# Reordering VectorE and ScalarE in the main stage of a state-space block: GpSimd's subtractions beside operations that read PSUM, and the first cap one step earlier

## The chip, the cores and the metric

The kernel runs on one core of one Trainium2 chip. The metric is device time in microseconds; the kernel before takes 1289.13 us, the median of 3 runs (1289.0 to 1291.75). A difference of about 0.2% is what such a measurement can tell from none.

## The reference

There are 32 sequences (batches) of 512 tokens with 256 features. `_L0_attn_ref` is a state-space block with a hidden width of 512, `_L0_ffn_ref` a projection with a quantised weight whose scale needs a maximum over all batches. Layer norms stand in front of both, and both results are added to what comes in.

```python
x = _lin(x, w1)
x = _depthwise_conv(x, conv_w, conv_b)
x = jax.nn.silu(x)
x_delta = jax.nn.softplus(_lin(x, dl_w, dl_b))
A_t = _lin(x, A_w, A_b)
A_bar = jnp.exp(-x_delta * A_t)
B_x = _lin(x, B_w, B_b)
A_cum = jnp.cumprod(A_bar, axis=1)
h = jnp.cumsum(B_x * A_cum, axis=1)
ssm_out = _lin(h, C_w, C_b) + _lin(x, D_w, D_b)
x_res = jax.nn.silu(_lin(ssm_out, w2))
z = ssm_out * x_res
out = ssm_out + _lin(z, w3)
```

## The kernel before

Features lie on the partitions and the 512 tokens of a batch along the free axis. The hidden width of 512 makes four tiles of 128 x 512, j = 0 to 3 (HD = 4); the 256 features make two, c or m = 0 and 1 (CD = 2). Each operand of a matmul is split in two fp32r parts, hi (a copy by ScalarE) and lo (the difference, by VectorE or GpSimd), and each product is three matmuls for each tile of 128 inputs.

The main stage is a software pipeline over steps t = 0 to 35. In step t, batch t gets its front (w1, convolution, silu), batch t - 1 its hidden tiles (dl, A and B products, the scans), batch t - 2 its output (C and D products, gate, mix, residual), batch t - 3 its statistics; the running extrema take in batch t - 4. `run_steps` (L246) writes steps 0 to 3 out, then loops. Every engine has its own `step(t, u)` with an order written by hand, and engines meet through counting semaphores alone, so each engine is a queue: an instruction that waits holds up all behind it. A last stage after the main stage clips and projects all batches (clip L1254 on VectorE, `split_lo` L1381 on GpSimd).

For one hidden tile j of a batch n the path is:
- TensorE: `hidden_product` (L408 to 410), with DL, A and B, into hidden_banks.
- ScalarE `exp_u` (L645): PSUM to softp. VectorE `cap` (L961): softp bounded from above, SBUF to SBUF. ScalarE `ln_1p` (L651). VectorE `delta_of` (L969, reads PSUM and softp), `delta_A` (L978, reads PSUM and delta), `decay_sum` (L986, a scan with delta as both inputs).
- ScalarE `decay` (L657). VectorE `gated_B` (L998, reads PSUM and cumul), `hidden_state` (L1006, a scan with gated as both inputs).
- ScalarE `hidden_hi` (L665), GpSimd `hidden_lo` (L1334, the subtraction h_lo; it waits for hidden_hi), TensorE `state_product` (L485 to 487), whose part m = 0 waits tile by tile for h_hi and h_lo.

softp, delta, cumul, gated and hsum have two tiles each (j % 2). Around this path, VectorE also does `x_stats` (L892) and `x_aggregate` (L905) of a coming batch, `x1_stats` (L1092) and `x1_aggregate` (L1102), `xn_lo_of` (L1034, two SBUF inputs), `split_s` (L1014), `extrema` (L1021 and 1022), `transpose_x` (L1042), `gated_ssm` (L1072), the taps of the convolution (L1048, 1055, which read PSUM), `x_lo_of` (L1062, two SBUF inputs) and `add_residual` (L1083, reads PSUM). The order of a step is that of `front` (step 1 has `second_front`) and then of `step`. On GpSimd a step is `x_norm_of(t + 1)` (four instructions of 128 x 4, after x_aggregate), `hidden_lo(t - 2, 3)`, `x1_norm_of`, the two `z_lo_of`, `hidden_lo(t - 1, 0)`, `(1)` and `(2)`; x_norm_of of the next step stands behind the last.

On ScalarE `ssm_out` (L728) takes ssm_out from PSUM twice, as s_hi and as s_buf; `split_s(0)` waits for both. `normalise_x(n)` (L681) writes the four tiles of xn for batch n = t + 1. xn holds the transposed batch before it until xn_lo_of has read it:

```python
def normalise_x(n, r):
    act.wait_ge(g_xnorm, n - 1)
    wait(act, v_xnlo, CD * n)
```

`normalise_x1` (L749) writes the four tiles of x1n. Table loads (L842, L859) stand before silu_gate and after hidden_hi(1).

SP issues all loads, moves and stores. In a step it issues load_residual(t - 2), store_x1(t - 3), move_x(t + 1) and load_x(t + 3).

Of the kernel before, what the change touches and what calls it, by code (L numbers as in the profile page):

```python
# [54 lines left out]
def build(nc, x, w1T, w2T, w3T, dlT, AT, BT, CT, DT, ffn_w, columns, gamma_row, beta_row, out):  # L55
# [14 lines left out]
    with ExitStack() as ctx:  # L70
# [173 lines left out]
        def absent(n):  # L244

            return isinstance(n, int) and not 0 <= n < B  # L246
# [4 lines left out]
        def t_is(t, value):  # L251
            return isinstance(t, int) and t == value

        def last(n):

            return isinstance(n, int) and n == B - 1
# [142 lines left out]
        def _(pe):  # L399
# [63 lines left out]
            def skip_product(n, r, m):  # L463

                if absent(n):
                    return
                if first(n):
                    pe.wait_ge(w_rest["D"], 1)
                    pe.wait_ge(v_conv, CD * (n + 1) + m + 1)
                else:  # L470
                    pe.wait_ge(v_x1, 2 * (n - 1) + m + 1)
                product(mb[:, m, :], "D", m, xs_hi[:, r], xs_lo[:, r], last=False)
# [69 lines left out]
            def step(t, u):  # L542
                if first(t):
                    head(t)
                    return
                DL, A, B_ = 0, 1, 2
                hidden_product(t - 1, 1 - u, 0, DL)
                hidden_product(t - 1, 1 - u, 0, A)
                hidden_product(t - 1, 1 - u, 1, DL)
                if t_is(t, 1):  # L550
                    ffn_sum()
                hidden_product(t - 1, 1 - u, 1, A)
                hidden_product(t - 1, 1 - u, 0, B_)
                if t_is(t, 1):
                    transpose_x(t)
                skip_product(t - 2, u, 0)
                if absent(t - 1):
                    skip_product(t - 2, u, 1)
                state_product(t - 2, u, 0)
                if not absent(t - 1):  # L560
                    skip_product(t - 2, u, 1)
                hidden_product(t - 1, 1 - u, 2, DL)
                state_product(t - 2, u, 1)
                hidden_product(t - 1, 1 - u, 3, DL)
                hidden_product(t - 1, 1 - u, 2, A)
                if last(t - 2):
                    pe.wait_ge(v_gated, HD * B)
                    transposes(0)
                    transposes(1)
                gate_product(t - 2, 0)  # L570
                gate_product(t - 2, 1)
                hidden_product(t - 1, 1 - u, 1, B_)
                front_product(t, 0)
                front_product(t, 1)
                hidden_product(t - 1, 1 - u, 3, A)
                hidden_product(t - 1, 1 - u, 2, B_)
                hidden_product(t - 1, 1 - u, 3, B_)
                mix(t - 2, 0)
                mix(t - 2, 1)
# [53 lines left out]
        def _(act):  # L633
            act.preload_act_table_set(SILU_TABLE)

            def split_hi_of(name):
                act.wait_ge(d_w[name], 16)
                act.activation(w_hi[name][:, :, :], raw[name], ACT.Copy).then_inc(w_top[name], 1)

            def exp_u(n, j):  # L640

                if absent(n):
                    return
                act.wait_ge(p_dl, HD * n + j + 1)
                act.activation(softp[:, j % 2, :], hb[:, 3 * (j % 2), :], ACT.Exp, bias=col("dl_b", j)).then_inc(a_exp, 1)  # L645
# [157 lines left out]
            def step(t, u):  # L803
                if first(t):
                    head(t)
                    return
                exp_u(t - 1, 0)
                if t_is(t, 1):
                    split_hi_of("B")
                    normalise_early(1, range(TT // 2))  # L810
                    ln_1p(t - 1, 0)
                    normalise_early(1, range(TT // 2, TT))
                    exp_u(t - 1, 1)
                    xn_hi_of(t, u, 0)
                else:
                    xn_hi_of(t, u, 0)
                    ln_1p(t - 1, 0)
                    exp_u(t - 1, 1)
                hidden_hi(t - 2, u, 3)
                xn_hi_of(t, u, 1)  # L820
                ln_1p(t - 1, 1)
                ssm_out(t - 2, 0, True)
                ssm_out(t - 2, 0, False)
                normalise_x(t + 1, 1 - u)
                if t_is(t, 1):
                    split_hi_of("C")
                    split_hi_of("D")
                if last(t - 1):
                    normalise(0)
                    normalise(1)  # L830
                decay(t - 1, 0)
                exp_u(t - 1, 2)
                ssm_out(t - 2, 1, False)
                ssm_out(t - 2, 1, True)
                exp_u(t - 1, 3)
                decay(t - 1, 1)
                ln_1p(t - 1, 2)
                ln_1p(t - 1, 3)

                silu = not (absent(t) and absent(t - 2))  # L840
                if silu:
                    act.preload_act_table_set(SILU_TABLE)  # L842
                silu_gate(t - 2, 0)
                silu_gate(t - 2, 1)
                z_hi_of(t - 2, 0)
                centre_tap(t, 0)
                z_hi_of(t - 2, 1)
                centre_tap(t, 1)
                if t_is(t, 1):
                    split_hi_of("w2")  # L850
                    split_hi_of("w3")
                silu_x(t, 0)
                silu_x(t, 1)
                x_hi_of(t, u, 0)
                x_hi_of(t, u, 1)
                hidden_hi(t - 1, 1 - u, 0)
                hidden_hi(t - 1, 1 - u, 1)
                if silu and not last(t - 2):
                    act.preload_act_table_set(EXP_LN_TABLE)  # L859
                decay(t - 1, 2)  # L860
                normalise_x1(t - 3, 1 - u)
                decay(t - 1, 3)
                hidden_hi(t - 1, 1 - u, 2)
                if last(t - 2):
                    normalise(2)
                    normalise(3)
# [12 lines left out]
        def _(dve):  # L879
# [224 lines left out]

            def front(t, u):
                gated_B(t - 2, 3)
                x_aggregate(t + 1)
                cap(t - 1, 0)
                xn_lo_of(t, 0)
                hidden_state(t - 2, 3)  # L1110
                x1_stats(t - 3, 1 - u)
                delta_of(t - 1, 0)
                cap(t - 1, 1)
                xn_lo_of(t, 1)
                delta_A(t - 1, 0)
                x_stats(t + 2, u)
                delta_of(t - 1, 1)
                split_s(t - 2, 0)
                decay_sum(t - 1, 0)
                delta_A(t - 1, 1)  # L1120
                x1_aggregate(t - 3)
                decay_sum(t - 1, 1)

# [37 lines left out]
            def step(t, u):  # L1161
                if first(t):
                    head(t)
                    return
                if t_is(t, 1):
                    second_front(t, u)
                else:
                    front(t, u)
                gated_B(t - 1, 0)
                cap(t - 1, 2)  # L1170
                split_s(t - 2, 1)
                if last(t - 2):
                    evacuate(0)
                    evacuate(1)
                cap(t - 1, 3)
                if not last(t - 3):
                    extrema(t - 4)
                transpose_x(t + 1, 1 - u)
                hidden_state(t - 1, 0)
                delta_of(t - 1, 2)  # L1180
                gated_ssm(t - 2, 0)
                gated_ssm(t - 2, 1)
                gated_B(t - 1, 1)
                delta_A(t - 1, 2)
                left_tap(t, 0)
                left_tap(t, 1)
                right_tap(t, 0)
                right_tap(t, 1)
                delta_of(t - 1, 3)
                hidden_state(t - 1, 1)  # L1190
                x_lo_of(t, u, 0)
                x_lo_of(t, u, 1)
                decay_sum(t - 1, 2)
                if last(t - 2):
                    extrema(t - 3)
                add_residual(t - 2, u, 0)
                if last(t - 2):
                    reduce_running(0)
                delta_A(t - 1, 3)
                gated_B(t - 1, 2)  # L1200
                decay_sum(t - 1, 3)
                hidden_state(t - 1, 2)
                add_residual(t - 2, u, 1)

            def evacuate(s):

# [210 lines left out]
```

## Time and profile before

| | |
|---|---|
| median of 3 runs | 1289.13 us |
| the profiled execution, its time | 1288.4 us |
| its span (first to last instruction) | 1286.6 us |
| mean granted TensorE clock | 0.989 |
| busy, share of the span: TensorE, VectorE, ScalarE, GpSimd | 95%, 97%, 73%, 43% |
| TensorE's weight loads | 79% |
| DMA engines, mean busy share | 25.8% |

Busy shares are means over the whole span; the main stage lasts till about 1130 us, the last stage from there on. In rows of the timeline the first number is the start, the second the duration, both in us; "x2" or "x4" joins neighbours of one kind to one row. In brackets stands the engine's idle time before an instruction and what ended it.

### The profile page before, as it was taken

How to read it: one execution, taken by the hardware profiler on the slowest of the kernel's cores; microseconds unless marked ns; L12 is line 12 of the kernel's file. 1: busy time of each engine (PE TensorE's matmuls, PEld its weight loads, DVE VectorE, ACT ScalarE, POOL GpSimd, SP SyncE). 2: the span in 40 equal slices, each digit the busy share in tenths (PEclk: the TensorE clock that was granted, in tenths of full speed). 3: DMA queues.
4: the chain of work that ended last, by engine and by line, in shares of the span. 5: the costliest groups of instructions: out<-in, count | busy, mean ns of one | idle time of the engine just before them, and what ended most of it. 6: DMA issues, size and time to landing. Idle time of an engine off the chain costs nothing. (4 is left out here: it accounts for less than half of the span.)

```text
span 1286.6 us, 20188 instructions
## 1 busy us (share of the span) xinstructions
PE 1219.5 (95%) x6113; PEld 1016.3 (79%) x6113; DVE 1250.0 (97%) x2027; ACT 934.8 (73%) x1558; POOL 553.9 (43%) x529
## 2 busy tenths in 40 slices
PE   8899999999999999999999999999999999958776
PEld 6688888888888888888888888888888888747775
DVE  7999999999999999999999999999999999979998
ACT  6767777777777777777777777777777776657884
POOL 3534433434434443443344344344434433326666
PEclk9999999999999999999999999999999999988999
DMA  6112211112222212222121222222122111135874
GB/s 181 50 50 66 67 57 58 54 59 62 61 61 62 63 51 66 65 65 65 53 61 53 61 61 61 61 62 60 54 65 65 49 50 60 40 116 168 278 263 162
DMA packets 102438, 101.95 MB, mean 79 GB/s; under 512 B 12032, under 2 KB 93952, under 8 KB 102400
## 3 DMA queue, kind: packets, MB, share of 16 engines
q1 hardware_dynamic: 102400, 101.50, 25.8%
q8 instruction: 17, 0.28, 0.1%
q14 instruction: 21, 0.17, 0.0%
HBM read 53.09 MB, written 32.63 MB: 67 GB/s over the span
## 5 line engine op out<-in xcount | busy, mean ns | idle before, releaser
L1334 POOL TENSOR_TENSOR h_lo<-temps,h_hi 128x512 fp32r<-128x512 f32 x128 | 216.4, 1700 | 213.6 <-ACT h_hi L665 213.6
L1342 POOL TENSOR_TENSOR z_lo<-z_buf,z_hi 128x512 fp32r<-128x512 f32 x64 | 82.0, 1300 | 226.6 <-ACT z_hi L740 226.6
L986 DVE TENSOR_TENSOR_SCAN temps<-temps 128x512 f32<-128x512 f32 x128 | 165.6, 1293 | 0.0
L1006 DVE TENSOR_TENSOR_SCAN temps<-temps 128x512 f32<-128x512 f32 x128 | 154.9, 1210 | 0.0
L657 ACT ACTIVATE temps<-temps 128x512 f32<-128x512 f32 x128 | 80.6, 630 | 60.1 <-DVE temps L986 57.2
L651 ACT ACTIVATE temps<-temps 128x512 f32<-128x512 f32 x128 | 77.1, 627 | 64.0 <-DVE temps L961 64.0
L1320 POOL TENSOR_SCALAR x_tmp<-x_mv 128x4 f32<-128x4 f32 x32 | 27.4, 858 | 200.2 <-DVE x_mv L1102 200.2
L485 PE MATMUL misc_banks<-h_hi,C_hi 128*128 128x512 f32 x256 | 103.2, 403 | 7.4 <-POOL h_lo L1334 7.4
L408 PE MATMUL hidden_banks<-xs_hi,dl_hi 128*128 128x512 f32 x256 | 101.2, 396 | 6.5 <-DVE xs_lo L1062 4.6
L665 ACT ACTIVATE h_hi<-temps 128x512 fp32r<-128x512 f32 x128 | 77.0, 625 | 36.3 <-DVE temps L1006 36.3
L410 PE MATMUL hidden_banks<-xs_hi,dl_lo 128*128 128x512 f32 x256 | 101.7, 397 | 0.0
L410 PE MATMUL hidden_banks<-xs_hi,A_lo 128*128 128x512 f32 x256 | 101.5, 396 | 0.0
L409 PE MATMUL hidden_banks<-xs_lo,dl_hi 128*128 128x512 f32 x256 | 101.4, 396 | 0.0
L409 PE MATMUL hidden_banks<-xs_lo,A_hi 128*128 128x512 f32 x256 | 101.2, 395 | 0.0
L487 PE MATMUL misc_banks<-h_hi,C_lo 128*128 128x512 f32 x256 | 101.2, 395 | 0.0
L410 PE MATMUL hidden_banks<-xs_hi,B_lo 128*128 128x512 f32 x256 | 101.0, 395 | 0.0
L486 PE MATMUL misc_banks<-h_lo,C_hi 128*128 128x512 f32 x256 | 101.0, 394 | 0.0
L408 PE MATMUL hidden_banks<-xs_hi,A_hi 128*128 128x512 f32 x256 | 100.9, 394 | 0.0
L409 PE MATMUL hidden_banks<-xs_lo,B_hi 128*128 128x512 f32 x256 | 100.7, 393 | 0.0
L408 PE MATMUL hidden_banks<-xs_hi,B_hi 128*128 128x512 f32 x256 | 100.2, 391 | 0.0
L998 DVE SCALAR_TENSOR_TENSOR temps<-hidden_banks,cols,temps 128x512 f32<-128x512 f32 x128 | 94.4, 738 | 1.6 <-issue 0.6
L969 DVE SCALAR_TENSOR_TENSOR temps<-hidden_banks,cols,temps 128x512 f32<-128x512 f32 x128 | 93.4, 729 | 1.2 <-ACT temps L651 1.2
(216 smaller groups left out, 3839.9 us busy)
## 6 DMA issues: line engine op xcount, KB each, us to landing
x_in<-x SPq DMA_DIRECT2D x128, 128.0 KB, 2.6
x_res<-x SPq DMA_DIRECT2D x32, 512.0 KB, 3.3
x_scratch<-x SPq DMA_DIRECT2D x30, 516.0 KB, 2.7
xn<-x_in SPq DMA_DIRECT2D x480, 32.0 KB, 1.9
temps<-x_scratch SPq DMA_DIRECT2D x12, 516.0 KB, 4.5
out<-temps SPq DMA_DIRECT2D x12, 512.0 KB, 3.2
out<-x SPq DMA_DIRECT2D x6, 512.0 KB, 3.1
runs<-x_scratch SPq DMA_DIRECT2D x4, 516.0 KB, 4.2
```

The source lines that it names most:

```text
L408: pe.matmul(bank, hi, x_hi[:, k, :], start=(k == 0), stop=False)
L409: pe.matmul(bank, hi, x_lo[:, k, :], start=False, stop=False)
L410: done = pe.matmul(bank, lo, x_hi[:, k, :], start=False, stop=(last and k == kt - 1))
L485: pe.matmul(mb[:, m, :], hi, h_hi[:, r, k, :], start=False, stop=False)
L486: pe.matmul(mb[:, m, :], hi, h_lo[:, r, k, :], start=False, stop=False)
L487: done = pe.matmul(mb[:, m, :], lo, h_hi[:, r, k, :], start=False, stop=(k == HD - 1))
L969: dve.scalar_tensor_tensor(out=delta[:, j % 2, :], in0=hb[:, 3 * (j % 2), :], scalar=col("dl_b", j), in1=softp[:, j % 2, :], op0=ALU.add, ...
L986: dve.tensor_tensor_scan(out=cumul[:, j % 2, :], data0=delta[:, j % 2, :], data1=delta[:, j % 2, :], initial=0.0, op0=ALU.add, op1=ALU.byp ...
L998: dve.scalar_tensor_tensor(out=gated[:, j % 2, :], in0=hb[:, 3 * (j % 2) + 2, :], scalar=col("B_b", j), in1=cumul[:, j % 2, :], op0=ALU.ad ...
L1006: dve.tensor_tensor_scan(out=hsum[:, j % 2, :], data0=gated[:, j % 2, :], data1=gated[:, j % 2, :], initial=0.0, op0=ALU.add, op1=ALU.bypa ...
L1334: pool.tensor_tensor(h_lo[:, r, j, :], hsum[:, j % 2, :], h_hi[:, r, j, :].bitcast(F32), ALU.subtract).then_inc(g_hlo, 1)
L1342: pool.tensor_tensor(z_lo[:, m, :], z_buf[:, m, :], z_hi[:, m, :].bitcast(F32), ALU.subtract).then_inc(g_zlo, 1)
```

## The change

On TensorE both skip products (D) come ahead of state_product(0) in every step. On VectorE the front of a step is reordered, cap of hidden tile 0 moves to the end of the step before, and in the last part delta_A(3), decay_sum(2) and add_residual(1) change places. On ScalarE exp_u and ln_1p of tile 0 move to the end of the step before as well (step 1 keeps its own for the first batch), normalise_x moves ahead of ln_1p of tile 1 (except in step 1), and the first two ssm_out and decay(0) are interleaved. No instruction is added or taken away.

```diff
@@ TensorE, step @@
                 skip_product(t - 2, u, 0)
-                if absent(t - 1):
-                    skip_product(t - 2, u, 1)
+                skip_product(t - 2, u, 1)
                 state_product(t - 2, u, 0)
-                if not absent(t - 1):
-                    skip_product(t - 2, u, 1)
                 hidden_product(t - 1, 1 - u, 2, DL)
@@ ScalarE, step @@
-                exp_u(t - 1, 0)
                 if t_is(t, 1):
+                    exp_u(t - 1, 0)
                     split_hi_of("B")
...
                 else:
                     xn_hi_of(t, u, 0)
-                    ln_1p(t - 1, 0)
                     exp_u(t - 1, 1)
                 hidden_hi(t - 2, u, 3)
                 xn_hi_of(t, u, 1)
-                ln_1p(t - 1, 1)
-                ssm_out(t - 2, 0, True)
-                ssm_out(t - 2, 0, False)
-                normalise_x(t + 1, 1 - u)
                 if t_is(t, 1):
+                    ln_1p(t - 1, 1)
+                    normalise_x(t + 1, 1 - u)
                     split_hi_of("C")
                     split_hi_of("D")
+                else:
+                    normalise_x(t + 1, 1 - u)
+                    ln_1p(t - 1, 1)
+                ssm_out(t - 2, 0, True)
                 if last(t - 1):
                     normalise(0)
                     normalise(1)
                 decay(t - 1, 0)
+                ssm_out(t - 2, 0, False)
                 exp_u(t - 1, 2)
...
                 decay(t - 1, 2)
                 normalise_x1(t - 3, 1 - u)
+                exp_u(t, 0)
                 decay(t - 1, 3)
+                ln_1p(t, 0)
                 hidden_hi(t - 1, 1 - u, 2)
@@ VectorE, front @@
                 gated_B(t - 2, 3)
+                delta_of(t - 1, 0)
                 x_aggregate(t + 1)
-                cap(t - 1, 0)
+                delta_A(t - 1, 0)
+                hidden_state(t - 2, 3)
                 xn_lo_of(t, 0)
-                hidden_state(t - 2, 3)
                 x1_stats(t - 3, 1 - u)
-                delta_of(t - 1, 0)
+                x_stats(t + 2, u)
                 cap(t - 1, 1)
                 xn_lo_of(t, 1)
-                delta_A(t - 1, 0)
-                x_stats(t + 2, u)
+                decay_sum(t - 1, 0)
                 delta_of(t - 1, 1)
+                delta_A(t - 1, 1)
                 split_s(t - 2, 0)
-                decay_sum(t - 1, 0)
-                delta_A(t - 1, 1)
                 x1_aggregate(t - 3)
                 decay_sum(t - 1, 1)
@@ VectorE, step @@
                 x_lo_of(t, u, 0)
                 x_lo_of(t, u, 1)
-                decay_sum(t - 1, 2)
+                delta_A(t - 1, 3)
                 if last(t - 2):
                     extrema(t - 3)
                 add_residual(t - 2, u, 0)
                 if last(t - 2):
                     reduce_running(0)
-                delta_A(t - 1, 3)
+                decay_sum(t - 1, 2)
+                add_residual(t - 2, u, 1)
                 gated_B(t - 1, 2)
                 decay_sum(t - 1, 3)
+                cap(t, 0)
                 hidden_state(t - 1, 2)
-                add_residual(t - 2, u, 1)
```

## Rows read from the trace of the kernel before

**Rows 1.** Stretches: PE, PEld, DVE, ACT, POOL busy, clock, DMA share, GB/s

```profile
88.00:122.25 34.25, 34.25 (x165) 28.39 (x165) 32.66 (x56) 25.71 (x44) 14.37 (x15) 1.00 0.22 63
122.25:156.90 34.65, 34.65 (x168) 28.70 (x167) 34.65 (x58) 25.51 (x44) 14.35 (x15) 1.00 0.21 62
988.70:1023.40 34.70, 34.49 (x166) 28.45 (x165) 34.70 (x59) 25.56 (x44) 14.41 (x15) 1.00 0.15 46
1023.40:1058.00 34.60, 34.40 (x166) 28.36 (x165) 33.58 (x54) 25.42 (x44) 14.34 (x15) 1.00 0.15 46
```

**Rows 2.** Waits from 502.85 to 537.51, one step; DVE has none

```profile
PE misc_banks L485 <- POOL h_lo L1334: 0.2, 1, 0.2
```

**Rows 3.** Timeline of TensorE around that wait

```profile
508.30 0.39 PE L487 MATMUL misc_banks<-h_hi,C_lo 128*128 128x512 f32 x1
508.90 0.47 PE L485 MATMUL misc_banks<-h_hi,C_hi 128*128 128x512 f32 x1 [0.21 <-POOL h_lo L1334]
```

**Rows 4.** Timeline of VectorE, the front of step t = 15

```profile
503.80 0.87 DVE L961 TENSOR_SCALAR temps<-temps 128x512 f32<-128x512 f32 x1
504.58 0.68 DVE L1034 TENSOR_TENSOR xn_lo<-xn,xn_hi 128x512 fp32r<-128x512 f32 x1
505.18 1.21 DVE L1006 TENSOR_TENSOR_SCAN temps<-temps 128x512 f32<-128x512 f32 x1
506.32 1.37 DVE L1092 BATCH_NORM_STATS2 x_stat<-x 128x6 f32<-128x256 f32 x4
507.62 0.73 DVE L969 SCALAR_TENSOR_TENSOR temps<-hidden_banks,cols,temps 128x512 f32<-128x512 f32 x1
508.27 0.77 DVE L961 TENSOR_SCALAR temps<-temps 128x512 f32<-128x512 f32 x1
```

**Rows 5.** Timeline of VectorE, later in the step: a cap, half of extrema

```profile
516.60 0.42 DVE L961 TENSOR_SCALAR temps<-temps 128x512 f32<-128x512 f32 x1
...
517.89 1.21 DVE L1021 TENSOR_TENSOR runs<-runs,x1n 128x1024 f32<-128x1024 f32 x1
```

**Rows 6.** Timeline of VectorE, the end of the step

```profile
530.07 1.27 DVE L1062 TENSOR_TENSOR xs_lo<-xs,xs_hi 128x512 fp32r<-128x512 f32 x2
531.25 1.22 DVE L986 TENSOR_TENSOR_SCAN temps<-temps 128x512 f32<-128x512 f32 x1
532.39 0.66 DVE L1083 TENSOR_TENSOR x<-x_res,misc_banks 128x512 f32<-128x512 f32 x1
532.96 0.74 DVE L978 SCALAR_TENSOR_TENSOR temps<-hidden_banks,cols,temps 128x512 f32<-128x512 f32 x1
533.70 0.75 DVE L998 SCALAR_TENSOR_TENSOR temps<-hidden_banks,cols,temps 128x512 f32<-128x512 f32 x1
534.37 1.53 DVE L986 TENSOR_TENSOR_SCAN temps<-temps 128x512 f32<-128x512 f32 x1
```

**Rows 7.** Timeline of GpSimd: the h_lo of one step

```profile
503.09 1.29 POOL L1334 TENSOR_TENSOR h_lo<-temps,h_hi 128x512 fp32r<-128x512 f32 x1 [2.94 <-ACT h_hi L665]
...
507.45 1.30 POOL L1334 TENSOR_TENSOR h_lo<-temps,h_hi 128x512 fp32r<-128x512 f32 x1
...
530.66 2.90 POOL L1334 TENSOR_TENSOR h_lo<-temps,h_hi 128x512 fp32r<-128x512 f32 x1 [3.63 <-ACT h_hi L665]
...
533.52 1.29 POOL L1334 TENSOR_TENSOR h_lo<-temps,h_hi 128x512 fp32r<-128x512 f32 x1
```

**Rows 8.** Timeline of ScalarE: four tiles of normalise_x and what follows; an exp_u

```profile
61.30 2.07 ACT L681 ACTIVATE xn<-x_in,x_norm 128x256 f32<-128x256 f32 x4
63.30 0.64 ACT L657 ACTIVATE temps<-temps 128x512 f32<-128x512 f32 x1
...
502.92 0.67 ACT L645 ACTIVATE temps<-hidden_banks,cols 128x512 f32<-128x512 f32 x1
```

**Rows 9.** Timeline of the last stage: a subtraction of GpSimd, a clip of VectorE

```profile
1208.44 1.28 POOL L1381 TENSOR_TENSOR xs_lo<-z_buf,xs_hi 128x512 fp32r<-128x512 f32 x1
...
1208.52 1.48 DVE L1254 TENSOR_SCALAR gate<-gate,scal 128x512 f32<-128x512 f32 x1
```

## The prediction

> **What bounds the kernel now.** I read the busy time by stretches first. From step t = 4 to step t = 29 a step takes 34.66 us (122.25 to 988.70 is 25 steps), and in such a step VectorE is busy for all of it, TensorE for 34.5 us, ScalarE for 25.5 and GpSimd for 14.4 [rows 1]. Two engines look full, so the waits decide. In a steady step VectorE waits for nobody, and TensorE waits once, for GpSimd's h_lo [rows 2]. Around that wait one matmul starts 0.60 us behind its predecessor where 0.23 is usual, and the next is some 0.07 late as well [rows 3]: TensorE loses 0.44 us in a step and could do it in 34.22. So VectorE's chain of instructions is the bound, and TensorE stands 0.44 us behind it.
>
> Inside that chain three instructions last longer than others of their kind, each while GpSimd runs a subtraction. The cap of j = 0 takes 0.87 us and that of j = 1 0.77 [rows 4], against 0.42 [rows 5]; the last decay_sum takes 1.53 against 1.22 [rows 6]. The subtractions beside them are those at 503.09, 507.45 and 533.52 [rows 7]. That is 0.45 + 0.35 + 0.31 = 1.11 us in a step. The change aims at these. Without them VectorE needs 34.66 - 1.11 = **33.55 us**, if nothing new makes it wait. From here on an instruction of VectorE costs its duration less 0.08, since the next one starts that much before its end (504.58 + 0.68 against 505.18) [rows 4].
>
> **The trade in front.** The new order starts a step with gated_B, delta_of, x_aggregate, delta_A, then hidden_state(3), xn_lo(0), the two statistics, cap(1). h_lo(2) then runs beside the first four, h_lo(3) beside the statistics: both subtractions are clear of every instruction that they hold up now. I take the whole 0.80 as gained. Bounds: 0.80, or 0.6 if h_lo(3) ends late, because x_aggregate now comes 0.65 later, and with it the statistics chain that stands ahead of h_lo(3) on GpSimd.
>
> But ScalarE's order changes too: normalise_x(t+1) is put ahead of ln_1p(1). normalise_x overwrites xn, so it waits for xn_lo(1), and ln_1p(1) is now queued behind it, with delta_of(1) on VectorE waiting for that. Count from the start of hidden_state(3): 1.13 for it, 0.60 for xn_lo(0), 1.30 twice for the statistics, 0.34 for cap(1), 0.68 for xn_lo(1) to its end: 5.35 [rows 4, 5]. ScalarE starts 0.03 later; its four tiles hold it for 2.00 us (the first two of [rows 8]); ln_1p takes 0.63 as the activation of that size in the second of them, and VectorE follows 0.03 later: 8.04. VectorE has only decay_sum(0), 1.14, to do after xn_lo(1) and stands ready at 6.41. **A new wait of 1.63 us, in every step.** It does not depend on TensorE, whose p_A and p_dl are long done.
>
> Behind ln_1p ScalarE now does s_hi(0), decay(0), s_buf(0). An activation from PSUM takes 0.67 [rows 8], the next starts 0.10 before its end, so s_buf(0) ends -0.10 + 0.57 + 0.53 + 0.67 = 1.67 after ln_1p. VectorE does delta_of(1) and delta_A(1) meanwhile, 1.34 with the start, and split_s(0) would start there: a **second wait of 0.36**.
>
> **The trade at the end of the step.** Take T as the end of decay_sum(2). ScalarE then does decay(2) (ends T + 0.66), the four tiles of normalise_x1, 1.98, and only then exp_u of the next batch, 0.67: its end is T + 0.03 + 0.53 + 1.98 + 0.67 = T + 3.21. VectorE does add_residual(1), waits till T + 0.69 for decay(2) (**0.19**, since decay_sum(2) was moved so close ahead of gated_B(2)), then gated_B(2) 0.66 and decay_sum(3) 1.14, and is at the moved cap at T + 2.49, which can start at T + 3.24: **a wait of 0.75**. decay(3) and ln_1p(0) then fit under hidden_state(2) and gated_B(3), at no cost; if VectorE were quicker there they would show.
>
> **The one term with two values: decay_sum(2) against h_lo(1).** Now decay_sum(2) follows x_lo(1) at 531.25 and holds GpSimd off: h_lo(0) lasts 2.90 us and ends 1.09 us after that scan's end of 532.47 [rows 6, 7]. In the new order delta_A(3) (0.66) and add_residual(0) (0.58) come between, so h_lo(0) gets in at x_lo(1)'s end, 531.33, and ends at 532.42. h_lo(1) starts 0.04 before that, at 532.38. decay_sum(2) is issued at 531.25 + 1.24 = 532.49, 0.11 us after it. What happens to a VectorE instruction issued just behind a subtraction is in the last stage: clip issued 0.08 after one takes 1.48 us, the subtraction keeps its 1.28 [rows 9]. And a held scan goes on 0.13 before the end of the subtraction (534.37 + 1.53 - 1.22 = 534.68 against 534.81) [rows 6, 7]. So decay_sum(2) starts in effect at 532.38 + 1.29 - 0.13 = 533.54: **1.05 us lost**. The other value is zero, if the scan comes first, as x_lo(1) does now (530.07 + 0.58 = 530.65, against 530.66). I take 1.05, since the lead of 0.11 is larger than that of the nearest row, 0.08. The last decay_sum loses its 0.31 no more.
> The Trainium skill, page SBUF — State Buffer, section Who interferes with whom, has the one that issues first keep the shared port pair for its whole instruction, and the other fully blocked. By it decay_sum(2) would lose the full distance to h_lo(1)'s end, 1.18 us; the row has 0.13 less, and the sum goes by the row.
>
> **TensorE.** The second skip product with its 6 matmuls now comes ahead of state_product(0), so that one needs h_lo(3) 6 x 0.23 = 1.4 us later; no work is added. This would remove the 0.44 us by itself. With VectorE's chain the longer one it brings nothing; TensorE will wait for h_lo(3) or split_s(1). p_ssm(0) comes later, but ScalarE gets to ssm_out(0) later still. SP's order is untouched, GpSimd's too; x_stats reads its batch 2 us earlier than now, which was loaded a step before.
>
> **Sum.** 33.55 + 1.63 + 0.36 + 0.19 + 0.75 + 1.05 = 37.53 us a step, 2.87 more than 34.66. Twenty-six steps: 74.6. Step t = 3 has no extrema (2 x 1.13 [rows 5]): 35.3 against 34.25 now, +1.0. Step t = 30 has no x_stats: 36.2 against 34.60, +1.6 [rows 1]. Steps 2 and 31 onwards have room on VectorE, and normalise_x is gone in 31: zero, bounds -1 to +2. Together +77 on the profiled execution's 1288.4, which is 0.7 below the median of 1289.13: **1366 us**.
>
> **Rivals.**
> (B) The scan wins the race with h_lo(1). For it: a lead of 0.11 us worked out from five rows can be off by as much. Then 36.48 a step, +1.82 x 26 = 47, and 0.5 in step 30: **1337**.
> (C) Faster: the new waits don't come, VectorE's 33.55 holds, and TensorE becomes the bound at 34.22. Place: delta_of(1) and the moved cap; it decides in this direction when what ScalarE puts ahead of the two, with all else, costs VectorE under 1.11 us. 0.44 x 26 = 11.4: **1277**. Against it: the wait on xn_lo(1) is in the code, and 2.00 + 0.63 us do not fit into 1.14.
> The Trainium skill, page Perfetto Trace Analysis, section Identifying the Most-Contended Engine, says that matmul busy time is a poor measure of TensorE's headroom and that the busy share of weight loads is a good one. That share is 28.45 of 34.70 us here, so by it TensorE would leave VectorE's whole 1.11 us to be gained in (C), 29 us: 1259. The trace speaks against it: matmuls of a steady step start every 0.23 us with one gap, and step 3, where VectorE has 1.6 us to spare, still takes 34.25.
> (D) Only the wait for normalise_x and its follower come, since ScalarE reaches exp_u earlier than I count and the scan wins: 33.55 + 1.99 = 35.54, +0.88 x 26 = 23: **1311**.
> (E) More than summed: a wait missed, or TensorE in the loop: 0.6 us a step more, **1382**.
>
> **Chances.** Forecast 0.56, B 0.19, C 0.07 (0.01 of it at 1259), D 0.06, E 0.10, and 0.02 for no change, where the waits just replace what is won. The range takes in the forecast, B and E: 1328 to 1384. A measurement of this kernel can tell 0.2%, 2.6 us, from no change: faster 0.07, same 0.02, slower 0.91.
>
> **What would show it.** In the changed profile: steps of 37.5 us; VectorE waits for ScalarE's ln_1p (delta_of) by 1.6 us, for exp_u (cap) by 0.75, for s_buf by 0.4, where it now waits for nobody; the caps at 0.42 us; a decay_sum of 2.3 us in each step and h_lo(0) at about 1.8; TensorE with waits of 3 us a step. Steps near 36.5 with no long scan mean B. I am wrong if delta_of(1) starts straight behind decay_sum(0).

## The result, and the profile after

The changed kernel takes 1348.66 us (median of 4 runs, 1345.84 to 1351.06) against 1289.14 before: a ratio of 1.0457, 95% interval 1.0438 to 1.0476. It is **slower by 4.6%**. The forecast was 1366, the range 1328 to 1384. The trace below is of the execution of 1351.06 us; in each kernel one execution was traced.

The stretches of two steps of the profile after, columns as in [rows 1]:

```profile
581.02:617.42 36.40, 34.75 (x166) 28.33 (x165) 33.91 (x58) 25.04 (x43) 17.16 (x14) 1.00 0.20 58
434.20:471.68 37.48, 34.77 (x159) 28.31 (x158) 35.00 (x58) 25.01 (x42) 16.09 (x14) 0.95 0.20 56
```

From step t = 4 to step t = 29 the main stage now has steps of two lengths, 36.4 and 37.5 us, where all had 34.66. Taken from one x_aggregate to the next, the steps t = 4 to 29 have a mean of 36.71; seven of them hold a decay_sum(2) of 2.3 us. VectorE, busy for all of a step in [rows 1], is idle for 2.5 us of either. The granted clock of 0.95 in the second row is not its cause: one stretch of 3.4 us at half clock falls into it, and other steps of 37.5 us have none (step 5, from 163.6 us on, is one).

The waits of the changed kernel from 500 to 900 us (total, times, longest), those of VectorE and TensorE; they answer to [rows 2]:

```profile
DVE temps L970 <- ACT temps L648: 16.9, 11, 1.5
PE misc_banks L485 <- POOL h_lo L1335: 15.6, 11, 2.5
DVE temps L962 <- ACT temps L642: 6.7, 11, 0.6
PE misc_banks L408 <- DVE s_lo L1015: 2.7, 11, 0.3
DVE temps L999 <- issue: 1.9, 11, 0.2
```

Each stands there eleven times, once in a step: delta_of(1) waits 1.54 us for ln_1p, the moved cap 0.61 for exp_u, gated_B(2) 0.17, and TensorE up to 2.5 for h_lo. VectorE had no wait in [rows 2].

The front on ScalarE, the cause of the 1.54 us:

```profile
576.13 2.08 ACT L678 ACTIVATE xn<-x_in,x_norm 128x256 f32<-128x256 f32 x4 [2.98 <-DVE xn_lo L1035]
578.12 0.61 ACT L648 ACTIVATE temps<-temps 128x512 f32<-128x512 f32 x1
```

and VectorE beside it:

```profile
570.75 1.22 DVE L1007 TENSOR_TENSOR_SCAN temps<-temps 128x512 f32<-128x512 f32 x1
571.88 0.67 DVE L1035 TENSOR_TENSOR xn_lo<-xn,xn_hi 128x512 fp32r<-128x512 f32 x1
572.46 1.40 DVE L1093 BATCH_NORM_STATS2 x_stat<-x 128x6 f32<-128x256 f32 x4
573.78 1.39 DVE L893 BATCH_NORM_STATS2 x_stat<-x_in 128x6 f32<-128x256 f32 x4
575.08 0.41 DVE L962 TENSOR_SCALAR temps<-temps 128x512 f32<-128x512 f32 x1
575.41 0.68 DVE L1035 TENSOR_TENSOR xn_lo<-xn,xn_hi 128x512 fp32r<-128x512 f32 x1
576.01 1.21 DVE L987 TENSOR_TENSOR_SCAN temps<-temps 128x512 f32<-128x512 f32 x1
578.76 0.75 DVE L970 SCALAR_TENSOR_TENSOR temps<-hidden_banks,cols,temps 128x512 f32<-128x512 f32 x1 [1.54 <-ACT temps L648]
579.62 0.75 DVE L979 SCALAR_TENSOR_TENSOR temps<-hidden_banks,cols,temps 128x512 f32<-128x512 f32 x1
580.43 0.69 DVE L1015 TENSOR_TENSOR s_lo<-s_buf,s_hi 128x512 fp32r<-128x512 f32 x1
```

xn_lo(1) ends at 576.09, the four tiles of normalise_x start at 576.13 and hold ln_1p back to 578.12. ScalarE was idle for 2.98 us just before them: ln_1p(1), 0.61 us long, could have run in the last 0.6 of them, as its cap ended at 575.49. The cap itself is down to 0.41 from the 0.77 of [rows 4]: what the change aims at does happen.

The race at the end of a step, two instances. In the first, decay_sum(2) is not held up and h_lo(1) takes 2.38 us; in the second the scan takes 2.31. VectorE first, then GpSimd:

```profile
562.58 1.22 DVE L987 TENSOR_TENSOR_SCAN temps<-temps 128x512 f32<-128x512 f32 x1
...
452.18 2.31 DVE L987 TENSOR_TENSOR_SCAN temps<-temps 128x512 f32<-128x512 f32 x1
```

```profile
562.53 2.38 POOL L1335 TENSOR_TENSOR h_lo<-temps,h_hi 128x512 fp32r<-128x512 f32 x1
...
450.34 3.07 POOL L1335 TENSOR_TENSOR h_lo<-temps,h_hi 128x512 fp32r<-128x512 f32 x2 [3.61 <-ACT h_hi L662]
```

The second row of GpSimd joins h_lo(0) and h_lo(1), which ends at 453.41. In both steps the record of h_lo(1) starts 0.05 to 0.06 us ahead of the scan's, and yet the scan is held up in one and not in the other.

### The profile page after: what moved, and what is told of

Its sections match the earlier page's. It is cut to its first block and busy times, and to the rows that moved or that the text cites. A ratio compares the mean times of both kernels' runs of the same rounds, so it can differ in the third digit from the quotient of the medians.

```text
span 1349.2 us, 20201 instructions
## 1 busy us (share of the span) xinstructions
PE 1236.3 (92%) x6113; PEld 1020.7 (76%) x6113; DVE 1239.0 (92%) x2027; ACT 921.6 (68%) x1558; POOL 614.0 (46%) x529
## 5 line engine op out<-in xcount | busy, mean ns | idle before, releaser
L1335 POOL TENSOR_TENSOR h_lo<-temps,h_hi 128x512 fp32r<-128x512 f32 x128 | 204.4, 1607 | 279.9 <-ACT h_hi L662 279.9
L678 ACT ACTIVATE xn<-x_in,x_norm 128x256 f32<-128x256 f32 x120 | 62.4, 591 | 86.8 <-DVE xn_lo L1035 84.0
L654 ACT ACTIVATE temps<-temps 128x512 f32<-128x512 f32 x128 | 80.2, 627 | 57.2 <-DVE temps L987 57.2
L485 PEld LDWEIGHTS misc_banks<-h_hi,C_hi 128*128 128x128 f32 x256 | 49.1, 192 | 70.6 <-issue 57.1
```

What stands on the lines that cost most here:

```text
L485: pe.matmul(mb[:, m, :], hi, h_hi[:, r, k, :], start=False, stop=False)
L1335: pool.tensor_tensor(h_lo[:, r, j, :], hsum[:, j % 2, :], h_hi[:, r, j, :].bitcast(F32), ALU.subtract).then_inc(g_hlo, 1)
```

## The experiments

Ratios are to the kernel before, run beside each on the same chip; the differences in us are of the medians, and everything on steps and waits is from the one traced execution. "Step" is the length from one x_aggregate to the next, t = 4 to 29.

**1. ScalarE's front put back** (e1_front_scalar), from the changed kernel:

```diff
                 else:
-                    normalise_x(t + 1, 1 - u)
                     ln_1p(t - 1, 1)
-                ssm_out(t - 2, 0, True)
+                    ssm_out(t - 2, 0, True)
+                    ssm_out(t - 2, 0, False)
+                    normalise_x(t + 1, 1 - u)
...
                 decay(t - 1, 0)
-                ssm_out(t - 2, 0, False)
```

> The changed kernel with ScalarE's front put back to ln_1p(1), s_hi(0), s_buf(0), normalise_x, decay(0). Theory (a chain on ScalarE behind xn_lo(1) makes VectorE wait 1.6 us at delta_of(1) and 0.36 at split_s(0)): both waits go, steps of 34.4 us where decay_sum(2) goes ahead of h_lo(1) and 35.5 where it does not, 26 x 2.0 = 52 us less than the changed kernel, some 1297 us. Rival (the wait is only where VectorE shows its lead, another engine has the same time): 1349, with the wait moved to another instruction.

1310.73 us, ratio 1.0173 (1.0158 to 1.0189): 38 us less than the changed kernel, not 52. Steps of 35.0 and 36.1 us: 1.4 less than 36.4 and 37.5, where 2.0 was expected. The wait at delta_of(1) is gone, so the chain on ScalarE is shown. The waits of VectorE that are left (500 to 900 us):

```profile
DVE temps L962 <- ACT temps L642: 6.7, 11, 0.6
DVE s_lo L1015 <- ACT s_hi L725: 2.3, 11, 0.2
DVE temps L999 <- issue: 1.9, 11, 0.2
```

The first and the third are those of the changed kernel, so they are no part of the 0.6 us missed. Most of that is two things. Split_s(1) has a new wait of 0.2, with the lost overlap 0.28, for s_hi(1), which TensorE's state_product(1) now sets. And delta_A(1) starts 0.10 us behind the end of delta_of(1) instead of 0.08 ahead of it (experiment 9): these 0.18 us stand in the changed kernel too, and this edit doesn't take them away.

Twelve of the 26 steps hold the long scan, against seven. But the traced execution is the slowest of the five, 1320.64 us; the others took 1307.58 to 1312.91, and how many long scans they had is not known.

**2. exp_u ahead of normalise_x1** (e2_exp_first), from the changed kernel:

```diff
-                normalise_x1(t - 3, 1 - u)
                 exp_u(t, 0)
+                normalise_x1(t - 3, 1 - u)
```

> The changed kernel with exp_u(t, 0) ahead of normalise_x1 on ScalarE. Theory: the wait of the moved cap (0.6 us in the trace) goes and nothing takes its place, 26 x 0.6 = 16 to 20 us less, some 1331 us. Rival (decay(3) or ln_1p(0), now behind the four tiles, is late instead): 1345 to 1352, with a wait at gated_B(3) or delta_of(0).

1329.92 us, ratio 1.0307 (1.0283 to 1.0330): 19 us less, steps of 35.7 and 36.8, again seven of 26 with the long scan. VectorE's wait at the cap is gone, and these two stay:

```profile
DVE temps L970 <- ACT temps L648: 16.9, 11, 1.5
DVE temps L999 <- issue: 2.0, 11, 0.2
```

The theory holds.

**3. decay_sum(2) directly behind x_lo(1)** (e3_scan_first), from the changed kernel:

```diff
+                decay_sum(t - 1, 2)
                 delta_A(t - 1, 3)
...
-                decay_sum(t - 1, 2)
                 add_residual(t - 2, u, 1)
```

> The changed kernel with decay_sum(2) directly behind x_lo(1), as before the change, the rest of its order kept. Theory: decay_sum(2) holds GpSimd off as it did before, so no long scan is left (8 steps x 1.09), the waits of gated_B(2) (0.17) and of the moved cap (0.6) go since the chain on ScalarE starts 1.2 us earlier, and h_lo(1) ends before decay_sum(3) needs the port: steps of 35.5 us, 26 x 0.8 + 9 = 30 us less, some 1317. Rival (moving a scan only moves the contention: decay_sum(3) takes 1.5 us again): 0.3 us a step less of that, some 1325.

1312.84 us, ratio 1.0188 (1.0172 to 1.0204): 36 us less. All steps take 35.43 us, and no decay_sum of the steady steps is longer than 1.22. One wait of VectorE is left:

```profile
DVE temps L970 <- ACT temps L648: 16.9, 11, 1.5
```

So one place in the order carried three costs: the race, the wait for decay(2) and the wait for exp_u. The rival's contention at decay_sum(3) didn't come.

**4. Both repairs** (e4_both), the edits of 1 and 3 together:

> The edits of the runs with ScalarE's front put back and with decay_sum(2) first, together. Theory: VectorE's chain is free of waits and of contention, 33.55 us, and TensorE bounds the step with 34.22: 0.44 x 26 = 11 us under the kernel before, some 1277 us, VectorE idle about 0.6 us a step. Rival (VectorE is slowed elsewhere once the steps are short, or TensorE has waits that the trace of before hides): 1285 to 1292.

1280.79 us (5 runs, 1278.04 to 1281.88), ratio **0.9934** (0.9921 to 0.9948): 0.7% faster than the kernel before. A step of it:

```profile
537.22:571.47 34.25, 34.25 (x165) 28.50 (x165) 33.71 (x58) 25.18 (x42) 15.14 (x15) 1.00 0.21 61
```

TensorE is busy for all of 34.25 us, without a gap between its matmuls, and VectorE for 33.71. Its only wait is in this row, for s_hi(1), which waits for TensorE:

```profile
DVE s_lo L1015 <- ACT s_hi L725: 5.1, 12, 0.4
```

The bound has passed from VectorE to TensorE. 26 x 0.4 = 10 us are gained there; 1.0 is given back in step t = 1 (32.25 against 31.24) and 1.6 in step t = 2 (37.15 against 35.54). In step 2 TensorE's clock falls to half for 3.4 us at 62 us; experiment 3, whose step 2 takes 35.53, has no such fall there. That this fall is the reason wasn't tried.

**5. The skip products together, alone** (e5_skip_alone), from the kernel before:

```diff
-                if absent(t - 1):
-                    skip_product(t - 2, u, 1)
+                skip_product(t - 2, u, 1)
                 state_product(t - 2, u, 0)
-                if not absent(t - 1):
-                    skip_product(t - 2, u, 1)
```

> The kernel before with the two skip products together, and nothing else of the change. Theory (VectorE's chain of 34.66 us bounds the step): TensorE's wait for h_lo(3) shrinks or moves to the next wait, the steps stay at 34.66 and the time at 1288 to 1289. Rival (TensorE's 0.44 us is on the path): 1277.

1287.61 us, ratio 0.9995 (0.9986 to 1.0004): no difference, steps of 34.66. TensorE's wait for h_lo is gone, and its weight loads wait now, for split_s (500 to 900 us):

```profile
PEld misc_banks L408 <- DVE s_lo L1011: 6.8, 12, 0.7
```

The 0.44 us of [rows 3] were slack: VectorE's chain was the bound.

**6. normalise_x ahead, alone** (e6_normalise_ahead), from the kernel before:

```diff
+                    normalise_x(t + 1, 1 - u)
                     ln_1p(t - 1, 1)
                     ssm_out(t - 2, 0, True)
                     ssm_out(t - 2, 0, False)
-                    normalise_x(t + 1, 1 - u)
```

> The kernel before with normalise_x ahead of ln_1p(1) and the two ssm_out on ScalarE (steps other than 1), and nothing else of the change. Theory: normalise_x starts at xn_lo(1)'s end, ln_1p(1) ends 2.7 us after it, delta_of(1) waits 0.8 us where x_stats and delta_A(0) hid most of it, and split_s(0) some 0.5 us more for s_buf: 26 x 1.3 = 34 us, some 1322. Rival (the cost in the changed kernel comes from VectorE's order and not from ScalarE's): 1289.

1323.2 us, ratio 1.0270 (1.0254 to 1.0286): 35 us more, steps of 35.93, as worked out. VectorE's waits are the two that were named:

```profile
DVE temps L975 <- ACT temps L651: 7.7, 11, 0.7
DVE s_lo L1020 <- ACT s_buf L728: 4.4, 11, 0.4
```

ScalarE's order costs this by itself, with VectorE's untouched.

**7. The scan later** (e7_scan_later), from the changed kernel:

```diff
-                decay_sum(t - 1, 2)
                 add_residual(t - 2, u, 1)
+                decay_sum(t - 1, 2)
```

> The changed kernel with add_residual(1) ahead of decay_sum(2), which so is issued 0.6 us later. Theory (whichever of decay_sum(2) and h_lo(1) is first holds the port; they are 0.05 to 0.07 us apart now): h_lo(1) is first in every step and decay_sum(2) takes about 1.7 us; gated_B(2) then waits 0.8 us for decay(2). All steps take 37.5 us, none 36.4: 18 x 1.09 = 20 us more than the changed kernel, some 1367. Rival (the long scans come from something else): a mix of both lengths again, near 1349.

1376.34 us, ratio 1.0685 (1.0669 to 1.0702). All steps take 37.50 us, and the scan takes 1.71 in each:

```profile
532.71 1.71 DVE L987 TENSOR_TENSOR_SCAN temps<-temps 128x512 f32<-128x512 f32 x1
535.17 0.75 DVE L999 SCALAR_TENSOR_TENSOR temps<-hidden_banks,cols,temps 128x512 f32<-128x512 f32 x1 [0.76 <-issue]
```

```profile
530.26 3.07 POOL L1335 TENSOR_TENSOR h_lo<-temps,h_hi 128x512 fp32r<-128x512 f32 x2 [3.62 <-ACT h_hi L662]
```

The row of GpSimd again joins h_lo(0) and h_lo(1); h_lo(1) ends at 533.33, and the scan, 1.22 us without a hold-up, ends 1.09 us behind it.

Moved clear of the tie, the scan is held up every time: the mix of two lengths came from that tie. The steps give 26 x 0.79 = 21 us over the changed kernel, and that is the difference of the two traced executions (1372.32 and 1351.06). The medians differ by 28: the three executions of this kernel that were not traced took 1375.99 to 1376.74, at mean granted clocks of 0.974 to 0.984 against 0.990 in the traced one. Whether the clock accounts for these 4 us was not tried.

**8. Both repairs, the second skip product put back** (e8_both_old_skip), from experiment 4, the edit of 5 undone:

> The kernel of the run with both repairs, with the second skip product back behind state_product(0). Theory: TensorE needs h_lo(3) 1.4 us sooner and has 0.44 us of room there, so it waits again; p_ssm(1) comes 1.4 us later after h_lo(3) and VectorE's split_s(1), which has a wait of 0.4 already, waits for it: steps of 34.7 to 35.2 us, 1290 to 1304. Rival (TensorE's order is free to choose as it only moves a wait within the engine): 1281.

1312.28 us, ratio 1.0188 (1.0172 to 1.0203), steps of 35.39, more than the 34.7 to 35.2 and the 1304 us at most that I gave. The waits from 500 to 900 us of TensorE and of VectorE:

```profile
PE misc_banks L485 <- POOL h_lo L1338: 10.2, 11, 0.9
```

```profile
DVE s_lo L1018 <- ACT s_hi L728: 17.0, 11, 1.6
```

The edit that was worth nothing alone is worth 31 us here. State_product(1) follows six matmuls later behind h_lo(3). The two waits fit the loop h_lo(3), state_product(1), s_hi(1), split_s(1), hidden_state(3) as the one that bounds now; that is read from the order of the program, and no run tests it.

**9. split_s(0) between delta_of(1) and delta_A(1)** (e9_apart), from experiment 1:

```diff
-                delta_A(t - 1, 1)
                 split_s(t - 2, 0)
+                delta_A(t - 1, 1)
```

> The kernel of the run with ScalarE's front put back, with split_s(0) between delta_of(1) and delta_A(1) on VectorE. Theory (an instruction that reads what the one directly ahead of it wrote starts 0.10 us after that one's end, not 0.08 before it): the gap of 0.10 goes, the steps where decay_sum(2) is first take 34.82 us instead of 35.00, some 5 us less in all than 1311. Rival (delta_A(1) waits for TensorE's p_A there, or for the bank): the gap stays in front of delta_A(1) or the instruction behind it, steps of 35.00.

1316.4 us, ratio 1.0203 (1.0184 to 1.0221). The gap went, but not the time. VectorE in this kernel:

```profile
526.79 0.72 DVE L970 SCALAR_TENSOR_TENSOR temps<-hidden_banks,cols,temps 128x512 f32<-128x512 f32 x1
527.43 0.68 DVE L1015 TENSOR_TENSOR s_lo<-s_buf,s_hi 128x512 fp32r<-128x512 f32 x1
528.03 0.74 DVE L979 SCALAR_TENSOR_TENSOR temps<-hidden_banks,cols,temps 128x512 f32<-128x512 f32 x1
```

and where the two stand next to each other, in experiment 4:

```profile
543.66 0.72 DVE L970 SCALAR_TENSOR_TENSOR temps<-hidden_banks,cols,temps 128x512 f32<-128x512 f32 x1
544.48 0.75 DVE L979 SCALAR_TENSOR_TENSOR temps<-hidden_banks,cols,temps 128x512 f32<-128x512 f32 x1
```

From one to the next start it is 0.64 us with split_s behind delta_of, and 0.82 with delta_A. The saved 0.18 turns up at split_s(1), whose wait grows from 0.2 to 0.4, since s_hi(1) comes no earlier:

```profile
DVE s_lo L1015 <- ACT s_hi L725: 4.4, 11, 0.4
```

Steps of 34.98 and 36.1, where experiment 1 has 35.00 and 36.1. The long scan came in 20 of 26 steps, against 12; 8 x 1.09 = 9 us make this traced execution (1326.43 us) slower than that of experiment 1 (1320.64). Both are the slowest of their kernels, and the executions of the two overlap (1312.08 to 1326.43, 1307.58 to 1320.64), so the medians don't tell the kernels apart. The gap's cause holds, the price of 5 us doesn't.

## Why the prediction came out as it did

- **The bound.** Right: VectorE's chain, with TensorE 0.44 us behind. Experiment 5 shows that this wait was slack, experiment 4 that TensorE's floor is the one worked out (34.25 measured, 34.22 forecast). The Trainium skill (page Perfetto Trace Analysis, section Identifying the Most-Contended Engine) judges TensorE's headroom by MFU, the useful share of its peak, and by the busy share of weight loads. The second would have left room on TensorE; in experiment 4 that share is 28.50 of 34.25 us, and TensorE has no gap left.
- **The gain in front.** Right: all caps of the steady steps at 0.42 us, the last decay_sum at 1.22.
- **delta_of(1) behind normalise_x.** 1.62 us with the lost overlap of 0.08, as forecast (1.63). Experiments 1 and 6 show it from both sides.
- **split_s(0).** 0.36 forecast, but 0.14 lost there (a gap of 0.06 where 0.08 of overlap is usual), because delta_A(1) ahead of it took 0.18 more than I counted. The sum of the two is nearly what was forecast.
- **gated_B(2) and the moved cap.** 0.17 and 0.61 as gaps, with the overlap 0.25 and 0.69 against 0.19 and 0.75. Experiments 2 and 3 take them away.
- **The race: the step that failed.** I took "1.05 us lost" in each step, "since the lead of 0.11 is larger than that of the nearest row". The price was right (2.31 against 1.22, 1.09 us), and so was rival B's step (36.40 against 36.48). But the lead in the trace is 0.05 to 0.07, less than that row's 0.08, and the scan was held up in seven of 26 steps: the term measured 7 x 1.09 / 26 = 0.3 us a step, not 1.05. In the other 19 steps it went as in rival B, to which I gave 0.19. Neither foresaw that both outcomes would occur in one execution, and that is mainly why 1348.66 lies between their 1366 and 1337.
- **What holds up what.** It is by the Trainium skill (page SBUF — State Buffer, section Who interferes with whom) a question of issue order. Experiment 7 agrees: the scan, issued 0.65 us behind h_lo(1), is held up in every steady step. In [rows 6] and [rows 7] the order of the records does not give it: h_lo(0) stands there from 530.66, decay_sum(2) starts at 531.25, directly behind x_lo(1), and yet the scan keeps its 1.22 us and h_lo(0) ends 1.09 us behind it.
- **The rest of the sum.** Steps 4 to 29 gave 53.4 us in the traced execution, where 74.6 were forecast; nearly all of the 21 us is the race. The steps ahead of them gave 5.0 (1.0 forecast) and those behind 4.2 (1.6 forecast), so two more terms were too small. Step 2 takes 36.9 us (35.5 before), where I had no change. Step 3 takes 36.3 (34.3 before), where I had 35.3: I took the whole time of the absent extrema off, but VectorE then comes too early to the first two taps of the convolution and waits for ScalarE, as it did before the change. With the lost overlaps these two waits are the 1.0 us:

```profile
111.31 0.75 DVE L1049 SCALAR_TENSOR_TENSOR xs<-misc_banks,cols,xs 128x511 f32<-128x511 f32 x1 [0.25 <-ACT xs L700]
112.69 0.75 DVE L1049 SCALAR_TENSOR_TENSOR xs<-misc_banks,cols,xs 128x511 f32<-128x511 f32 x1 [0.62 <-ACT xs L700]
```

- **TensorE's edit.** Priced at nothing. Experiment 5 shows that for the kernel before; in the changed kernel it was not taken out alone. That it would be needed once the others are mended was not in the forecast; experiment 8 shows it.

## What to carry to other kernels

When an order is written by hand, an instruction that is moved ahead on one engine is paid for by what now stands behind it: look for the instruction that it waits for, and who waits for its successor. Here a good order on VectorE (with two repairs 0.7% faster than the kernel before) was made 4.6% slower than that kernel by four tiles on ScalarE and by one scan put where its two consumers had no cover. Where two engines come to a shared resource within a few hundredths of a microsecond, forecast both outcomes and a share for each, not the likelier one alone.

## What the hardware showed beyond the forecast

- Delta_A(1), which reads what the delta_of(1) directly ahead of it wrote, starts 0.10 us behind that one's end; VectorE's instructions otherwise start 0.08 ahead of it, unless they wait. That is 0.18 us. It is the only such pair in a step, so other pairs are not shown.
- With GpSimd's record 0.05 to 0.07 us ahead of the scan's, either can hold the other up: leads of 0.05 to 0.066 stand in both groups of steps of the changed kernel. The scan lost in 7 of 26 steps there and in experiment 2, in 12 in experiment 1, in 20 in experiment 9, each counted in one execution. The executions of these four kernels lie 5 to 14 us apart, those of the other six 1 to 4, so the count may change from one execution to the next as well as with the edit; one trace each can't tell.
- TensorE's granted clock fell to half for 3.4 us at four places of the changed kernel's main stage behind its first steps (207, 282, 466 and 978 us), where it is idle for 1.7 to 2.7 us a step; the kernel before has no such fall there. Idle time alone does not account for it: in experiment 7 TensorE is idle for 2.7 us in every step (34.76 busy of 37.50), and its traced execution has none there either.
